# Attention with a second convolution: the projections of V, K and Q one slot earlier in each period

**Profiler page.** How to read it: one execution, slowest core, us unless ns; L and a number is a source line. 1 busy time by engine, 2 the same in 40 slices (tenths; PEclk the granted TensorE clock), 3 DMA queues, 4 the chain that set the end, 5 groups by cost and what they waited for, 6 DMA issues and landing times.

```text
span 2269.0 us, 32364 instructions
## 1 busy us (share of the span) xinstructions
PE 2134.5 (94%) x9260; PEld 1584.2 (70%) x9260; DVE 1718.1 (76%) x2354; ACT 1801.4 (79%) x2653; POOL 1726.8 (76%) x967
## 2 busy tenths in 40 slices
PE   7988999999999999999998999999999999999987
PEld 6867767777667777677776777776777666666653
DVE  3377778777778777778777787777787888888874
ACT  3477878878878878788877788788888888888885
POOL 3377777977778877779876688777788788888885
PEclk9998999999999999999999999999999999999999
DMA  4111221222442221211434212212233311111110
GB/s 172 56 55 57 73 91 46 81 82 92 137 131 72 83 82 65 92 67 60 135 109 135 90 48 82 82 65 91 77 116 120 102 47 47 46 46 46 46 56 37
DMA packets 109827, 182.41 MB, mean 80 GB/s; under 512 B 12624, under 2 KB 32080, under 8 KB 109776
## 3 DMA queue, kind: packets, MB, share of 16 engines
q1 hardware_dynamic: 109776, 181.72, 23.9%
HBM read 108.27 MB, written 73.40 MB: 80 GB/s over the span
## 4 chain that ended last, share of the span: by engine, by line
PE 46%; POOL 30%; issue 12%; ACT 7%; DVE 4%; ACTq 0%; POOLq 0%; DMA 0%; DVEq 0%; SPq 0%
POOL s_sb L768 19%; PE s_ps L380 5%; PE s_ps L381 5%; PE s_ps L382 5%; PE pv_ps L418 4%; POOL nat_sum L756 3%; POOL s_sb L765 3%; PE w_ps L382 3%; PE w_ps L380 3%; PE pv_ps L380 3%; PE w_ps L381 3%; PE pv_ps L381 3%; PE pv_ps L382 3%; PE p_ps L423 2%; PE w_ps L423 2%
## 5 line engine op out<-in xcount | busy, mean ns | idle before, releaser
L768 POOL TENSOR_TENSOR s_sb<-s_sb,max_all 128x1024 f32<-128x1024 f32 x480 | 1149.7, 2417 | 0.0
L848 DVE TENSOR_TENSOR max_sb<-s_ps,max_sb 128x1024 f32<-128x1024 f32 x480 | 585.0, 1219 | 133.4 <-ACT s_sb L600 128.0
L600 ACT ACTIVATE s_sb<-s_ps 128x1024 f32<-128x1024 f32 x512 | 525.7, 1027 | 196.1 <-PE s_ps L382 151.7
L380 PE MATMUL s_ps<-q_hi,k_lo 128*128 128x512 f32 x1024 | 473.2, 462 | 21.5 <-DVE max_sb L845 8.0
L871 DVE TENSOR_TENSOR sum_sb<-p_ps,sum_sb 128x512 f32<-128x512 f32 x704 | 479.5, 681 | 0.0
L626 ACT ACTIVATE p_ps<-s_sb 128x512 f32<-128x512 f32 x768 | 436.2, 592 | 1.8 <-DVE sum_sb L871 1.6
L756 POOL TENSOR_TENSOR nat_sum<-odd_nat,nat_sum 128x512 f32<-128x512 f32 x224 | 294.2, 1313 | 164.8 <-ACT odd_nat L630 164.8
L863 DVE TENSOR_TENSOR even_lo<-p_ps,even_hi 128x512 fp32r<-128x512 f32 x512 | 350.9, 685 | 88.8 <-ACT p_ps L626 87.0
L381 PE MATMUL s_ps<-q_lo,k_hi 128*128 128x512 f32 x1024 | 405.1, 396 | 0.0
L382 PE MATMUL s_ps<-q_hi,k_hi 128*128 128x512 f32 x1024 | 404.9, 395 | 0.0
L765 POOL TENSOR_TENSOR s_sb<-s_sb,max_all 128x512 f32<-128x512 f32 x64 | 80.7, 1282 | 286.2 <-ACT max_all L638 286.2
(11 more groups left out here) (124 smaller groups left out, 3216.4 us busy)
## 6 DMA issues: line engine op xcount, KB each, us to landing
x_raw<-in_x_dram SPq DMA_DIRECT2D x220, 256.0 KB, 3.7
out_dram<-x_raw SPq DMA_DIRECT2D x124, 256.0 KB, 3.5
s_sb<-in_x_dram SPq DMA_DIRECT2D x9, 1024.0 KB, 8.0
q_hi_scratch<-stage_hi SPq DMA_DIRECT2D x31, 256.0 KB, 2.0
q_lo_scratch<-stage_lo SPq DMA_DIRECT2D x31, 256.0 KB, 2.3
q_hi<-q_hi_scratch SPq DMA_DIRECT2D x31, 256.0 KB, 3.2
q_lo<-q_lo_scratch SPq DMA_DIRECT2D x31, 256.0 KB, 3.5
k_hi_scratch<-stage_hi SPq DMA_DIRECT2D x24, 256.0 KB, 2.0
```

Of the source, the lines that this page charges most:

```text
L380: pe.matmul(o, a_lo, b_hi, start=start, stop=False)
L600: act.activation(s_sb[:, p, :, :], s_ps[:, p % 2, :, :], ACT.Copy).then_inc(s_saved, 1)
L768: pool.tensor_tensor(s_sb[:, p, :, :], s_sb[:, p, :, :], max_all[:, None, :].broadcast_to([P, 2, QC]), ALU.subtract)\
L848: dve.tensor_tensor(max_sb[:, :, :], s_ps[:, p % 2, :, :], max_sb[:, :, :], ALU.max)\
```

**Old kernel.**

| | before |
|---|---|
| median of 3 runs | 2272.13 us (2269.39 to 2275.32) |
| profiled execution: its time, and its span | 2270.83 us, 2269.0 us |
| granted TensorE clock, mean over the span | 0.989 of full speed |
| TensorE (PE) busy | 2134.5 us, 94% |
| ScalarE (ACT) busy | 1801.4 us, 79% |
| GpSimd (POOL) busy | 1726.8 us, 76% |
| VectorE (DVE) busy | 1718.1 us, 76% |
| chain that ended last, by engine | PE 46%, POOL 30%, issue 12%, ACT 7%, DVE 4% |

**Reference program.**

```python
xf = x.reshape(b, c, n)
q = jnp.einsum('oc,bcn->bon', wq, xf) + bq[:, None]      # 128 rows, likewise k and v
k = jnp.einsum('oc,bcn->bon', wk, xf) + bk[:, None]
v = jnp.einsum('oc,bcn->bon', wv, xf) + bv[:, None]
energy = jnp.einsum('bci,bcj->bij', q, k)
attn = jax.nn.softmax(energy, axis=-1)
out = jnp.einsum('bcj,bij->bci', v, attn)
out = jnp.einsum('oc,bcn->bon', wo, out) + bo[:, None]
x = out.reshape(b, c, h, w) + x
...
xr = jnp.transpose(x, (0, 2, 3, 1)).reshape(B, H, W, CB, CD)      # 4 blocks of 128 channels
out = jnp.einsum('bhwij,ijk->bhwik', xr, wc)
out = out.reshape(B, H, W, C).transpose(0, 3, 1, 2)
return jax.nn.gelu(x + out, approximate=False)
```

**Patch.** All places at which the projections happen within a period move one slot up: V's products from slots 2 to 5 to slots 1 to 4, K's from 7 to 9 to 6 to 8, Q's from 11 to 13 to 10 to 12. Their evacuations (V_OUT_AT, K_OUT_AT, Q_OUT_AT), the stores of the staging tiles, the load of x for the second layer (Y_LOAD_AT) and the low part of x on GpSimd (XS_AT) move with them; the high part of x on ScalarE goes by V_AT. The split of a (A_AT), the lag of nat_sum and the second layer's first product at slot 15 stay.

```diff
-        V_AT = 2
-        V_OUT_AT = 6
-        K_AT = {7: (0,), 8: (1, 2), 9: (3,)}
-        K_OUT_AT = 10
-        Q_AT = {11: (0,), 12: (1, 2), 13: (3,)}
-        Q_OUT_AT = 14
-        Y_LOAD_AT = 10
+        V_AT = 1
+        V_OUT_AT = 5
+        K_AT = {6: (0,), 7: (1, 2), 8: (3,)}
+        K_OUT_AT = 9
+        Q_AT = {10: (0,), 11: (1, 2), 12: (3,)}
+        Q_OUT_AT = 13
+        Y_LOAD_AT = 9
         A_AT = 3
-        XS_AT = 5
+        XS_AT = 4
         NAT_LAG = 3
```

**Effect.** The kernel now needs 2.9% more time.

| | before | after |
|---|---|---|
| median | 2271.66 us (4 runs, 2269.39 to 2275.32) | 2337.05 us (4 runs, 2335.38 to 2339.83) |
| ratio to before, 95% interval | | 1.0287 (1.027 to 1.0305) |
| span of the profiled execution | 2269.0 us | 2333.6 us |
| granted TensorE clock, mean | 0.989 | 0.973 |
| PE busy | 2134.5 us | 2164.1 us |

The change costs 65 us, where 23 us of gain were forecast. The wait at slot 15 is gone, as expected: no row of after has L423 on w_ps waiting for VectorE's stage_lo. New waits stand in its place. These are waits of after in the stretch 300 to 1700 us (who waited for whom: us in total, times, longest).

A forecast was written before the change was run, and what follows sets the result against it. In periods with projections TensorE was taken to bound the kernel from about slot 7, with GpSimd pacing ScalarE in the first slots. 2272 - 52 (slot 15 wait) + 29 (earlier split of x) = 2249 us, range 2222 to 2270.

The forecast's parts named there:

- The wait at slot 15: Second layer's first product waits for Q to leave w_ps, 2.25 us each; nearly all was to go, 23 periods, 52 us.
- The step that failed: End of the period: VectorE would have its sums ready in time, so the tail moves up; part of the 52 us.
- The loss that was forecast: First half of the period: GpSimd's earlier split of x delays ScalarE and K's first product; 1.2 us a period, 29 us.
- The way to a slowdown that the forecast named: Delayed V evacuation stalls K's first product and the next scores: 3 us a period, 72 us lost, 2292 us; slower 0.11.
- the 52 us of gain: Removing the slot 15 wait of TensorE, 2.25 us in each of 23 periods, was to save this much.

**Why the prediction was wrong.**

**The wait at slot 15 did go.** The forecast was that the first product of the second layer, which waited 2.25 us a period for Q to leave the bank w_ps, would wait no more. In the changed kernel that wait is gone.

**The step that failed was the next one: that VectorE would have its sums ready, so that the end of the period moves up with it.** The second product of the second layer, one step behind, needs VectorE's last sum. In the kernel before that sum was only just in time. First VectorE's row, then TensorE's, at the end of one period before: start, us, instruction.

```profile
1148.60 0.68 DVE L871 TENSOR_TENSOR sum_sb<-p_ps,sum_sb 128x512 f32<-128x512 f32 x1
```

```profile
1150.11 1.02 PE L423 MATMUL p_ps<-x_raw,M_sb 128*128 128x512 f32 x2
```

The sum ended at 1149.28 us and was used at 1150.11: 0.83 us to spare, and 0.83 to 0.86 in 18 of the last 22 periods with projections. The rest of the 2.25 us was to be had only if VectorE came to this sum earlier too. The periods of the kernel before that have no projections show this next wait: no Q holds the bank there at slot 15, and the second product waits 1.03 us (7.2/7) for the sums. This is its row for 1800 to 2200 us (us in total, times, longest).

```profile
PE p_ps L423 <- DVE sum_sb L871: 7.2, 7, 1.0
```

In the changed kernel VectorE came to the sum later. The same place reads:

```profile
1265.90 1.12 PE L423 MATMUL p_ps<-x_raw,M_sb 128*128 128x512 f32 x2 [2.57 <-DVE sum_sb L871]
```

2.25 us were removed and 2.57 put in one product further on. With all projections two slots earlier, so that the evacuations fall on even slots again, the wait at slot 15 was gone too, and the kernel took 2275.8 us, 0.1% above before: TensorE then waited 0.9 us for the sums and 1.0 us ahead of K's first product.

**What made VectorE late is the parity of the slot, which the forecast did not look at.** V, K and Q left their bank in slots 6, 10 and 14 and now leave in 5, 9 and 13. In an odd slot VectorE has one tile to split and sum, in an even one two, so at an odd slot it reaches the evacuation early. ScalarE reaches it late: its copy stands behind the save of the scores and the exponential for the next, even slot, which is twice as wide. These are ScalarE's rows and then VectorE's around V's evacuation in the changed kernel.

```profile
1226.21 1.03 ACT L600 ACTIVATE s_sb<-s_ps 128x1024 f32<-128x1024 f32 x1
1227.13 1.05 ACT L615 ACTIVATE even_hi<-s_sb 128x1024 fp32r<-128x1024 f32 x1
1228.08 0.48 ACT L595 ACTIVATE stage_hi<-w_ps 128x384 fp32r<-128x384 f32 x1
1228.45 0.28 ACT L596 ACTIVATE stage_nat<-w_ps 128x128 f32<-128x128 f32 x1
```

```profile
1224.90 0.68 DVE L871 TENSOR_TENSOR sum_sb<-p_ps,sum_sb 128x512 f32<-128x512 f32 x1
1228.83 0.56 DVE L839 TENSOR_TENSOR stage_lo<-w_ps,stage_hi 128x384 fp32r<-128x384 f32 x1 [3.24 <-ACT stage_nat L596]
1229.30 1.21 DVE L848 TENSOR_TENSOR max_sb<-s_ps,max_sb 128x1024 f32<-128x1024 f32 x1
```

In the kernel before, V left at the even slot 6, and VectorE's row there is:

```profile
1186.50 0.56 DVE L839 TENSOR_TENSOR stage_lo<-w_ps,stage_hi 128x384 fp32r<-128x384 f32 x1 [0.30 <-ACT stage_nat L596]
```

In the changed kernel the scores for the running maximum were saved at 1227.24, but the maximum ran at 1229.30, behind the low part that VectorE was waiting to make. The Trainium skill ("TensorE: Matmul & The Clock Gate", section "Architectural detail: the array is 16× 32×32, not 1× 128×128") calls VectorE's and ScalarE's queues strict FIFO. The trace agrees: 3.24 us of standstill, the last 1.6 us of them with ready work behind it. Over the three evacuations VectorE stood still about 7.8 us a period, against 1.6 before.

The chain that ended last, which in the kernel before went from Q's low part straight on to TensorE, shows what that does at Q's evacuation in the changed kernel (start, us, what):

```profile
1258.54 0.68 ACT stage_hi L591
...
1259.92 0.39 DVE max_sb L848
...
1261.65 0.68 DVE sum_sb L871
1262.33 0.60 DVE even_lo L863
...
1263.44 1.21 DVE max_sb L848
...
1265.17 0.69 DVE sum_sb L871
1265.90 1.12 PE p_ps L423 x2
```

From Q's evacuation to the end of the slots VectorE is the chain. With Q's low part alone put behind the next maximum, 60 of the 65 us came back (2276.9 us); with the low parts of V, K and Q all moved so, 75 us (2262.0 us). The latter is 11 us under the kernel before, measured beside it at 2273.0. The same reordering in the kernel before made it 16 us slower (2290.8 against 2274.4 us), so it undoes what the odd slots cost and isn't a gain of its own.

**The loss that was forecast was sized right in its waits.** The earlier split of x on GpSimd was to cost 1.2 us a period by a later evacuation of V. V's low part ran 1.2 us later than with the split put back (27.3 against 26.1 us from the period's start), and TensorE waited 1.88 us ahead of K's first product, 1.3 more than before. With the split put back the kernel took 2286.4 us: 51 us came back, more than 1.2 us in each of 23 periods, because the clock came back as well.

The way to a slowdown that the forecast named, a later evacuation of V that holds up K's first product and, behind the running maximum, the next scores, for 3 us a period, was seen in the trace at V's evacuation. Its 2292 us still fell 45 us short, since it booked the 52 us of gain in full and no loss at the evacuations of K and Q or through the clock.

**The second thing that was missed is TensorE's clock.** Right behind the wait ahead of K's first product, in the period shown above, the granted clock fell to its low level. Windows of 2 us of the changed kernel (length, TensorE busy, granted clock, DMA share, GB/s):

```profile
1228.00:1230.00 2.00, 0.48 (x2) 1.00 0.00 0
1230.00:1232.00 2.00, 1.91 (x7) 0.67 0.56 193
1232.00:1234.00 2.00, 2.00 (x6) 0.50 0.29 63
```

The products there start 0.43 us apart instead of 0.23. The Trainium skill ("TensorE: Matmul & The Clock Gate", "Part 1: The HAM clock gate (the "warmup" mystery)") gives the engine two states, 1.2 and 2.4 GHz; 0.50 and 1.00 are these two. Counting a period at a mean clock of 0.98 as one such stretch and one at 0.95 as two, the changed kernel has 28 in the last 22 periods with projections, the kernel before 5, the one with Q's low part reordered 7, the one with the split put back 11. By their place in the period, 20 of the 28 follow the wait ahead of K's first product, 6 the wait for the sums, and 2 stand early in the first period of an image. A stretch costs 1.4 to 1.6 us, read from periods of one kernel that differ in nothing else (68.6 and 70.2 us before).

**The sum.** These 22 periods take 71.84 us on average against 69.03, 2.81 us more, times 23 the 65 us. By the count, (28 - 5) x 1.5 / 22 = 1.6 us of it is the clock, and about 1.2 us are waits. The known ones make 1.6 us, 2.57 for the sums and 1.3 ahead of K against 2.25 saved; 0.4 us is not placed. So, by this estimate, somewhat more than half of the loss is charged through TensorE's clock, which fell at least once in every period.

The main cause of the slowdown is that VectorE stands still at the evacuations in odd slots, 7.8 us a period, with ready work behind it: with its low parts alone moved behind that work, and all else as changed, the kernel took 2262.0 us, 75 us less. The earlier split of x had to join it. With the split alone put back, VectorE still stood 6.1 us a period, but only 13 us of loss against the kernel before were left (2286.4 against 2273.0). At even slots an earlier split cost almost nothing (2275.8 us). An earlier split with all else as in the kernel before was not tried.

**What stays open.** Why the clock fell behind the wait ahead of K in 20 of 22 periods of the changed kernel, but only in 5 of 22 with Q's low part moved, although that wait was the same 1.88 us in both, no run here settles. That the clock's share would come back by itself if TensorE had other work in the wait was not tried. Moving K's products a slot later, to take the wait ahead of them away, made it slower still (2365.8 us): the standstill moved to the next scores, which waited 2.93 us for the running maximum.

**What to carry to other kernels.**

A wait at the end of a period is worth only what the next wait behind it leaves: read how long before its use the next input is ready (0.83 us here) before booking the whole of it. When work that passes through several in-order engines is moved in a schedule whose slots alternate, look at each engine's program on both sides of the new place: who arrives first, how long it stands, and what ready work is behind it. Where a standstill of a late step can't be avoided, put the ready work ahead of it in program order.

**What was not expected of the hardware.**

Standstills of TensorE of 1.9 us were followed by about 3 us at half the clock in 20 of 22 periods of the changed kernel; 1.4 to 1.6 us are lost each time. Whether it falls is not set by the length of the standstill alone: with the same 1.88 us, the clock fell there in only 5 of 22 periods of another order of VectorE's work, and the longer 2.25 us at the end of the period in the kernel before saw a fall at their end in 4 of 22.
